# The first chunk of c1 moved behind D's products, W0's first pieces loaded behind W1, and the first window of x selected on TensorE

### Which function is being tuned?

```python
base = curr = inputs                  # (512, 40, 16): batch b, field, d
for Wk, bk in zip([W0, W1, W2], [b0, b1, b2]):
    z = einsum('bid,bjd->bdij', base, curr)
    curr = einsum('bdij,ijh->bhd', z, Wk) + bk[None, :, None]   # (512, 100, 16)
    logit.append(curr)
out = sum(concatenate(logit, axis=1), axis=-1) @ lin_w + lin_b  # (512, 1)
```

### What was edited?

Chunk 0's window x_b is no longer loaded: two selection matmuls make it, half by half, and VectorE forms chunk 0 from them after both halves of x have been split. W0's first two pieces are loaded behind W1, their high and low parts made later, and c1's chunk 0 stands behind all of D's groups on TensorE. The passes of a chunk come in another order, high by z_high, high by z_low, low by z_high, and each waits for its own operand alone. The matmuls of zeros are 10 instead of 14, the constant is made and copied earlier, and some stores of D change between the queues of SyncE and ScalarE.

```diff
--- before.py
+++ after.py
@@ -52,7 +52,7 @@
 
 LOW_AT = 64
 SW = 128 + C - 1
-WARM = 14
+WARM = 10
 OR = 4
 ON = B // OR
 E_AT = 0
@@ -115,7 +115,7 @@
         c1_ps = [ctx.enter_context(nc.psum_tensor(f"c1_ps{i}", [128, N], fp32)) for i in range(2)]
         q_ps = [ctx.enter_context(nc.psum_tensor(f"q_ps{i}", [128, N], fp32)) for i in range(2)]
 
-        sel_ps = (q_ps[0], c1_ps[1])
+        sel_ps = (c1_ps[0],) + (c1_ps[1], q_ps[0]) * (SELECTED // 2 + 1)
         warm_ps = q_ps[1][:, 0:B]
         v_ps = q_ps[1][:, 0:J]
         vt_ps = q_ps[1][0:J, B:B + DR]
@@ -126,12 +126,14 @@
         d_dram = nc.dram_tensor("d_dram", [DR, DW * J], fp32, kind="Internal")
 
         xb_loaded = [sem(f"xb_loaded{c}") for c in range(C)]
-        xa_first, xb_first = sem("xa_first"), sem("xb_first")
+        xa_first = sem("xa_first")
         xa_loaded = [sem(f"xa_loaded{i}") for i in range(2)]
         w0_loaded = [sem(f"w0_loaded{i}") for i in range(len(WC_CUTS) - 1)]
         w1_loaded = [sem(f"w1_loaded{i}") for i in range(len(W1_CUTS) - 1)]
         w2_loaded = [sem(f"w2_loaded{i}") for i in range(VP)]
-        small_loaded, selected = sem("small_loaded"), sem("selected")
+        small_loaded = sem("small_loaded")
+        selected, selected_first = sem("selected"), sem("selected_first")
+        formed_first = sem("formed_first")
         d_stored = sem("d_stored")
         dpair_loaded = [sem(f"dpair_loaded{i}") for i in range(len(WQ_CUTS) - 1)]
         out_stored = sem("out_stored")
@@ -202,12 +204,12 @@
             load_first_xa(0, xa_first)
             load_first_xa(1, xa_loaded[0])
             sp.dma_start(small_sb[:, :], small).then_inc(small_loaded, 16)
-            load_w0(0)
             for i in range(VP):
                 load_w2(i)
-            load_w0(1)
             for i in W1_ORDER:
                 load_w1(i)
+            load_w0(0)
+            load_w0(1)
             load_w0(2)
             load_w0(3)
             for c in range(SELECTED + 1, C):
@@ -217,10 +219,11 @@
             sp.wait_ge(dgroup_copied, 3)
             store_d(sp, 0, LEFT, 0, 2 * GI, (0, DB))
             store_d(sp, 1, LEFT + UPPER_AT[0], 0, 2 * GI, (DR - DB, DR))
+            store_d(sp, 0, LEFT + F, 0, RIGHT, (32, DR))
+            store_d(sp, 1, LEFT - 2 * GI, 0, 2 * GI, (0, 32))
             sp.wait_ge(dgroup_copied_dve, 1)
             store_d(sp, 0, LEFT + 2 * GI, 2 * GI, GI, (0, DB))
             store_d(sp, 1, LEFT + UPPER_AT[2], 2 * GI, GI, (DR - DB, DR))
-            store_d(sp, 1, 0, 3 * GI - (LEFT - 2 * GI), LEFT - 2 * GI, (0, 32))
             sp.wait_ge(dgroup_copied, 4)
             store_d(sp, 0, LEFT + 3 * GI, 3 * GI, GI, (4, 4 + DB))
             store_d(sp, 1, LEFT + UPPER_AT[3], 3 * GI, GI, (10, 10 + DB))
@@ -253,11 +256,11 @@
 
                 u, c = divmod(m, C)
                 dve.wait_ge(xa_loaded[u % 2], it * 16 + 16 * (u // 2 + 1))
-                if 0 < m <= SELECTED:
+                if m <= SELECTED:
                     dve.wait_ge(selected, m)
-                    x_b = sel_ps[m % 2][0:K, :]
+                    x_b = sel_ps[m][0:K, :]
                 else:
-                    dve.wait_ge(xb_loaded[c], it * 32 + 16 * (u + 1 if c == 0 or c > SELECTED else u))
+                    dve.wait_ge(xb_loaded[c], it * 32 + 16 * (u + 1 if c > SELECTED else u))
                     x_b = xb_z[0:K, c, :]
                 nc.vector.tensor_tensor(xb_z[0:K, c, :], x_a[0:K, u % 2, :], x_b, ALU.mult).then_inc(z_done, 1)
 
@@ -283,11 +286,10 @@
                 nc.vector.tensor_tensor(prod[:, cols], q_ps[1][0:J, cols], c1_sb[1][:, cols],
                                         ALU.mult).then_inc(last_done, 1)
 
-            def form_first(h, xa_half, xb_half):
+            def form_first(h):
                 cols = slice(h * B, (h + 1) * B)
-                dve.wait_ge(xa_half, 16)
-                dve.wait_ge(xb_half, 16)
-                return nc.vector.tensor_tensor(xb_z[0:K, 0, cols], x_a[0:K, 0, cols], xb_z[0:K, 0, cols], ALU.mult)
+                dve.wait_ge(selected_first, h + 1)
+                return nc.vector.tensor_tensor(xb_z[0:K, 0, cols], x_a[0:K, 0, cols], sel_ps[0][0:K, cols], ALU.mult)
 
             def split_x(h):
                 cols = slice(h * B, (h + 1) * B)
@@ -321,23 +323,24 @@
                     if m > C:
                         split(it, m - 1)
 
-            form_first(0, xa_first, xb_first)
             split_x(0)
-            form_first(1, xa_loaded[0], xb_loaded[0]).then_inc(z_done, 1)
             split_x(1)
-            split(0, 0)
+            form_first(0).then_inc(formed_first, 1)
+            form_first(1).then_inc(z_done, 1)
             form(0, 1)
             form(0, 2)
+            split(0, 0)
+            form(0, 3)
             split(0, 1)
+            form(0, 4)
             split(0, 2)
-            form(0, 3)
-            form(0, 4)
-            form(0, 5)
             copy_d(2)
             split(0, 3)
+            form(0, 5)
+            split(0, 4)
             form(0, 6)
-            for m in range(4, C):
-                split(0, m)
+            split(0, 5)
+            split(0, 6)
             first_weights(0)
             first_weights(1)
             products(0, C, 2 * C)
@@ -385,44 +388,41 @@
                 nc.scalar.activation(chunks(wc_high, WC_CUTS[i], WC_CUTS[i + 1]),
                                      w0_sides[0:K, WC_CUTS[i]:WC_CUTS[i + 1], 0, :], ACT.Copy).then_inc(wc_highs, 1)
 
-            def load_first_xb(h, loaded):
-                cols = slice(h * B, (h + 1) * B)
-                act.dma_start(xb_z[:, 0, cols], xw[0:128, cols]).then_inc(loaded, 16)
-
             def round_xa(h, loaded):
                 cols = slice(h * B, (h + 1) * B)
                 act.wait_ge(loaded, 16)
                 nc.scalar.activation(x_split[0:K, cols], x_a[0:K, 0, cols], ACT.Copy).then_inc(xa_high, 1)
 
-            load_first_xb(0, xb_first)
-            load_first_xb(1, xb_loaded[0])
             round_xa(0, xa_first)
             round_xa(1, xa_loaded[0])
             act.wait_ge(small_loaded, 16)
             nc.scalar.activation(select_r[:, :], select_sb, ACT.Copy).then_inc(select_rounded, 1)
+            act.wait_ge(formed_first, 1)
             round_high(0, 0)
-            cast_w0(0)
+            act.wait_ge(const_done, 1)
+            nc.scalar.activation(const_sb[:, :], const_ps, ACT.Identity, bias=linb,
+                                 scale=float(D)).then_inc(const_copied, 1)
             round_high(0, 1)
-            round_high(0, 2)
             act.wait_ge(v_multiplied, 1)
             nc.scalar.activation(v_rows[:, :], v_ps, ACT.Copy).then_inc(v_rows_copied, 1)
-            act.wait_ge(const_done, 1)
+            round_high(0, 2)
             act.wait_ge(v_turned, 1)
             nc.scalar.activation(v_sb[:, :], vt_ps, ACT.Copy).then_inc(v_copied, 1)
-            nc.scalar.activation(const_sb[:, :], const_ps, ACT.Identity, bias=linb,
-                                 scale=float(D)).then_inc(const_copied, 1)
-            cast_w0(1)
             copy_d(4)
             copy_d(0)
             copy_d(1)
-            act.wait_ge(dgroup_copied, 3)
-            store_d(act, 0, LEFT + F, 0, RIGHT, (32, DR))
-            store_d(act, 1, LEFT - 2 * GI, 0, 2 * GI, (0, 32))
             round_high(0, 3)
+            cast_w0(0)
             copy_d(3)
+            cast_w0(1)
+            act.wait_ge(dgroup_copied_dve, 1)
+            store_d(act, 1, 0, 3 * GI - (LEFT - 2 * GI), LEFT - 2 * GI, (0, 32))
+            round_high(0, 4)
             cast_w0(2)
             cast_w0(3)
-            for m in range(4, BODY):
+            round_high(0, 5)
+            round_high(0, 6)
+            for m in range(C, BODY):
                 if m == GATHER_AT:
                     act.wait_ge(equals_cleared, 1)
                     act.wait_ge(d_stored, 16 * DS)
@@ -467,8 +467,8 @@
                                         chunks(wc_high, c0, c1).bitcast(fp32), ALU.subtract).then_inc(wc_ready, 1)
 
             sum_w0(0)
+            sum_w0(1)
             low_w0(0)
-            sum_w0(1)
             low_w0(1)
             sum_w0(2)
             sum_w0(3)
@@ -489,20 +489,19 @@
 
         @block.tensor
         def _(pe):
-            def chunk_products(ps, high, low, m):
+            def chunk_pass(ps, w, z, m, first, last):
 
                 c, slot = m % C, m % SLOTS
-                for k, (w, z) in enumerate(((high, z_high), (low, z_high), (high, z_low))):
-                    for h in range(2):
-                        last = nc.tensor.matmul(ps[0:J, h * B:(h + 1) * B], w[0:K, c * J:(c + 1) * J],
-                                                z[0:K, slot, h * B:(h + 1) * B],
-                                                start=(c == 0 and k == 0), stop=(c == C - 1 and k == 2))
-                return last
+                for h in range(2):
+                    end = nc.tensor.matmul(ps[0:J, h * B:(h + 1) * B], w[0:K, c * J:(c + 1) * J],
```

(58 more changed lines are left out.)

### Where does the old version spend its time?

The page is one execution under the profiler, slowest core; times in us unless marked ns, Lnnn a source line. Parts: engine busy times, 40 slices in busy tenths (PEclk is TensorE's granted clock), DMA queues, the critical chain, the costliest instruction groups (busy, mean ns, idle before and its releaser), DMA issues.

```text
span 179.1 us, 2565 instructions
## 1 busy us (share of the span) xinstructions
PE 173.1 (97%) x800; PEld 118.0 (66%) x800; DVE 153.1 (85%) x141; ACT 72.9 (41%) x80; POOL 11.9 (7%) x20
## 2 busy tenths in 40 slices
PE   6799998999999999999999999999999999999995
PEld 1264665767777777777777777777777777777772
DVE  0799966299999999999999999999999999995012
ACT  2554900064643364426442654255424641450020
POOL 3251804000000000000000000000000000000000
DMA  5999844999879577847794778577857760000000
GB/s 159 400 413 399 268 111 115 407 419 408 264 236 328 140 231 231 327 141 231 231 328 138 225 232 264 188 220 226 284 171 225 232 202 0 0 0 4 0 0 0
DMA packets 12668, 37.59 MB, mean 210 GB/s; under 512 B 2548, under 2 KB 3668, under 8 KB 12660
## 3 DMA queue, kind: packets, MB, share of 16 engines
q1 hardware_dynamic: 11408, 36.39, 61.2%
q10 hardware_dynamic: 1252, 1.09, 2.3%
HBM read 36.40 MB, written 1.07 MB: 209 GB/s over the span
## 4 chain that ended last, share of the span: by engine, by line
PE 85%; DMA 6%; DVE 4%; SPq 2%; issue 1%; ACT 0%; DVEq 0%
PE q_ps L497 42%; PE c_ps L497 39%; DMA x_a<-xa 3%; DVE xb_z L262 2%; DMA pair_sb<-d_dram 1%; SPq L172 1%; DMA d_dram<-w_d 1%; PE q_ps L562 1%; PE q_ps L506 1%; PE c_ps L541 1%; SPq L166 1%; PE c_ps L636 1%; PE q_ps L541 1%; PE c_ps L640 0%; DVE w_post L283 0%
## 5 line engine op out<-in xcount | busy, mean ns | idle before, releaser
L366 ACT ACTIVATE z_high<-xb_z 126x1024 fp32r<-126x1024 f32 x56 | 59.2, 1061 | 81.6 <-DVE xb_z L262 77.6
L269 DVE TENSOR_TENSOR z_low<-xb_z,z_high 126x1024 fp32r<-126x1024 f32 x56 | 68.7, 1231 | 0.5 <-ACT z_high L366 0.4
L262 DVE TENSOR_TENSOR xb_z<-x_a,xb_z 126x1024 f32<-126x1024 f32 x50 | 61.3, 1226 | 3.7 <-DMA xb_z<-xw 3.7
L497 PE MATMUL c_ps<-z_high,wc_high 126*101 126x512 f32 x112 | 35.4, 397 | 0.3 <-DVE z_low L269 0.3
L497 PE MATMUL c_ps<-z_high,wc_low 126*101 126x512 f32 x112 | 35.0, 394 | 0.0
L497 PE MATMUL c_ps<-z_low,wc_high 126*101 126x512 f32 x112 | 35.0, 394 | 0.0
L497 PE MATMUL q_ps<-z_high,wq_high 126*101 126x512 f32 x108 | 34.0, 396 | 0.9 <-DVE wq_low L312 0.9
L497 PE MATMUL q_ps<-z_high,wq_low 126*101 126x512 f32 x108 | 33.8, 394 | 0.0
L497 PE MATMUL q_ps<-z_low,wq_high 126*101 126x512 f32 x108 | 33.7, 393 | 0.0
L497 PEld LDWEIGHTS c_ps<-z_high,wc_high 126*101 126x101 f32 x112 | 18.2, 165 | 8.8 <-ACT z_high L366 1.0
L497 PEld LDWEIGHTS c_ps<-z_high,wc_low 126*101 126x101 f32 x112 | 18.5, 165 | 7.5
(11 more groups left out here) (58 smaller groups left out, 61.5 us busy)
## 6 DMA issues: line engine op xcount, KB each, us to landing
xb_z<-xw SPq DMA_DIRECT2D x50, 512.0 KB, 4.4
x_a<-xa SPq DMA_DIRECT2D x7, 512.0 KB, 5.1
w_post<-w1x SPq DMA_DIRECT2D x4, 512.0 KB, 8.7
w_d<-w2h SPq DMA_DIRECT2D x4, 404.0 KB, 6.3
pair_sb<-w_pairs SPq DMA_DIRECT2D x3, 202.0 KB, 9.9
xb_z<-xw ACTq DMA_DIRECT2D x2, 256.0 KB, 4.6
x_a<-xa SPq DMA_DIRECT2D x2, 256.0 KB, 4.7
d_dram<-w_d SPq DMA_DIRECT2D x2, 189.4 KB, 3.7
```

The source lines that it names most:

```text
L262: nc.vector.tensor_tensor(xb_z[0:K, c, :], x_a[0:K, u % 2, :], x_b, ALU.mult).then_inc(z_done, 1)
L269: nc.vector.tensor_tensor(z_low[0:K, m % SLOTS, :], xb_z[0:K, c, :], z_high[0:K, m % SLOTS, :].bitcast(fp32), ALU.subtract).then_inc(low_d ...
L366: nc.scalar.activation(z_high[0:K, m % SLOTS, :], xb_z[0:K, m % C, :], ACT.Copy).then_inc(high_done, 1)
L497: last = nc.tensor.matmul(ps[0:J, h * B:(h + 1) * B], w[0:K, c * J:(c + 1) * J], z[0:K, slot, h * B:(h + 1) * B], start=(c == 0 and k == 0 ...
```

### How fast was the old version?

| what | value |
|---|---|
| median of 3 runs (lowest to highest) | 180.6 us (180.23 to 180.7) |
| the profiled execution's own time; its span | 180.91 us; 179.1 us |
| TensorE busy / VectorE / ScalarE / GpSimd | 173.1 / 153.1 / 72.9 / 11.9 us |
| chain that ended last | PE 85%, DMA 6%, DVE 4% |
| GB/s in the first five slices of 4.48 us | 159, 400, 413, 399, 268 |
| xb_z<-xw on ScalarE's queue | 2 loads of 256 KB, 4.6 us to landing |
| matmuls of zeros (L550) | 14, 5.5 us busy |
| granted TensorE clock | 1.00 in every stretch |

### What did the forecast say?

The bound was taken to be the chain ending at the first q matmul: c1's chunks, ending near 27.9 us, replace the gathers and start q 0.6 to 1.3 us earlier than 28.55, giving 179.7 us, range 178.7 to 180.6.

### What happened to the run time?

Change in run time: +0.56%.

The changed kernel takes 181.47 us (181.33 to 181.74), against 180.52 us before in the same session: ratio 1.0056, 95% interval 1.0036 to 1.0075. It is slower by 0.95 us; 179.7 us and faster was forecast. The traced execution took 181.38 us, with a span of 179.6 us.

The account below looks back on a forecast made before the run.

Parts of the forecast that it names:

- from q's start the end follows: From the first q matmul TensorE runs nearly without a gap, so whatever moves that start moves the kernel's end.
- c1's chunks end at 27.9: On TensorE before q: chunk 0 ends near 19.5 us, six chunks of 1.4 us end near 27.9, setting q's start.
- Two terms of that sum: Before c1's chunk 0: W0's first piece lands near 15.5 us; GpSimd's two sums take 0.83 and 1.46 us.
- W0's first low part: On GpSimd, before c1's chunk 0: takes 1.27 us after the two sums and ends near 19.0 us.
- that D's gathers could go when D's stores are done: Before q: gathers follow D's stores, move up 1.3 to 2 us and would let q start near 26.5 us.
- D comes 2 us sooner: D's products: some 0.8 MB less ahead of W2 and W1; TensorE free at about 16.5 instead of 18.56 us.
- the reordered passes count as nothing: In the chunk passes on TensorE: their new order was counted as no gain or loss.
- the stores come 1.3 to 2 us earlier: Behind D's products: D's copies, stores and gathers all move up by 1.3 to 2 us.
- The rival named for a slower outcome: W0 a microsecond later, or TensorE slow in D and chunks: q near 29.4 us, kernel 181.4 us; slower chance 0.16.

### Why was the prediction wrong?

The changed kernel took 181.47 us against 180.52 before, and 179.7 was forecast: GpSimd, which now gets all of W0 late, held the buffer into which D is gathered until 24.75 us, and so held the gathers 1.4 us longer than D's stores did.

**What it rested on.** With less loaded ahead of it, D would come sooner, and its gathers would no longer set the start of the first q matmul; the seven c1 chunks, with chunk 0 now behind D, would, at 27.9 us instead of 28.55.

**Right: from q's start the end follows.** q began at 28.55 us before and at 29.36 after, and the span from there to the end was 150.55 and 150.24 us.

**Right, in part by luck: c1's chunks end at 27.9.** They ended at 28.05. Two terms of that sum were off and cancelled. W0's first piece was summed from 16.54 us, not 15.5; but GpSimd's two sums took 0.36 and 0.54 us where 0.83 and 1.46 had been read from the kernel before, so W0's first low part, which c1's first chunk needs, was there at 19.0, as forecast.

**Wrong, and the main cause: that D's gathers could go when D's stores are done.** The gathers write into pair_sb, the buffer that holds W0, and so wait for GpSimd to finish all of W0's four pieces. The prediction counted GpSimd's work up to the first low part and asked only when c1 could start; it did not ask when GpSimd would be through. With W0's first pieces loaded behind W1 and their parts made after that, GpSimd had all four pieces to do from 16.54 us and was busy, but for 0.18 us, until 24.53; before, it was done with two of the four by 15.04 and with all by 22.03. The wait for D's stores ended at 23.4 us; the small memset in pair_sb, which GpSimd makes when it is done with W0 and for which the gathers wait (its gate), held them to 24.79, and TensorE stood 1.32 us idle between c1 and q.

What shows it: with a buffer of its own for the gathered D, and no gate behind W0, the kernel took 179.82 us, 1.65 less, and q followed c1 without a wait. With the gate about 1.0 us later it took 182.14 us, 0.67 more; the same delay in the kernel before cost nothing (180.49 us). With W0's first two pieces loaded, cast and subtracted at the old places, chunk 0 still behind D, it took 179.78 us. So where this gate does not bind, the rest of the change brings 0.65 to 0.75 us against the kernel before in the same sessions (180.47 and 180.53 us). That both times lie near the forecast of 179.7 does not bear out each of its terms, as the late load of W0 is undone in the second.

**Which half of the late W0 it was.** With only the two loads put back it took 181.22 us, spread from 180.01 to 181.76: GpSimd then waited over 5 us for ScalarE's first high part, which the change has put behind D's copies. The late load and the late cast both delay GpSimd, and undoing the load leaves the late cast; the cast was not put back alone.

**Wrong, without effect on the time: D comes 2 us sooner.** About 0.8 MB less ahead of W2 and W1, at 400 to 413 GB/s, was to free TensorE of D at 16.5 us. Its first c1 matmul behind D began at 17.54, where it had been 18.56, so D came 1.0 us sooner. The DMA engines did not keep their rate: from 4 to 6 us they moved 245 GB/s, 362 before. And the 0.3 MB of W0 bought nothing of it: with its two loads back ahead of W2 and W1, VectorE copied its group of D at 16.77 us (16.61 with the casts back too), against 16.81 with the late load. In those two runs DMA moved 317 and 308 GB/s from 4 to 6 us; why the rate is lower with the late load was not tested.

**Wrong, and in the change's favour: the reordered passes count as nothing.** The gathers left 1.16 us later than before (24.79 against 23.63), but q started only 0.81 later. Before, q's first matmul waited for the low part of its weights:

```profile
28.12 0.37 DVE L312 TENSOR_TENSOR wq_low<-pair_sb,wq_high 126x202 fp32r<-126x202 f32 x1
...
28.55 0.71 PE L497 MATMUL q_ps<-z_high,wq_high 126*101 126x512 f32 x2 [0.86 <-DVE wq_low L312]
```

After, the first two passes need the high part alone, and q started at 29.36 us, while VectorE had only begun that subtraction, at 29.34.

**Wrong, and smaller: the stores come 1.3 to 2 us earlier.** VectorE's copy of a D group began at 16.81 us instead of 18.03, and the last store was issued at 19.26 instead of 21.37. But the wait for them ended at 23.4, only some 0.2 us ahead of before. The DMA traffic of the changed kernel from 21.2 to 24.3 us, in 40 equal slices, shows when the last of it moved:

```profile
GB/s 52 26 26 26 0 0 0 0 0 0 0 0 0 26 0 0 26 0 26 0 0 0 0 0 0 0 0 0 0 0 0 0 0 0 0 0 0 0 0 0
```

Nearly all had been moved by 21.5 us, and three more slices with a little traffic, the last near 22.6, came ahead of the signal at 23.4. With W0's load and casts at the old places the wait for the stores ended at 22.6. Why a few packets trail stays open. By an estimate this would have cost little without GpSimd's gate: gathers that leave at 23.4 us let q start about 4.6 us later (24.79 to 29.36 in this trace), near 28.0, just when c1 is done.

**The rival named for a slower outcome** was W0 landing a microsecond late, or TensorE still at its slow rate, with q at 29.4 and 181.4 us. Its numbers were met, but by coincidence: W0 did land 1 us later than assumed, yet c1 ended on time, and TensorE had a granted clock of 1.00 in every stretch, with D's 505-column matmuls at 0.59 us and c1's chunks at about 1.40 us each, as before.

### What carries over to other kernels?

When a load is moved back, follow its buffer as well as its data: list everyone who waits for that memory to be free, and add up the work of the engine that frees it to its end, not to the first result that someone needs. Ask also what the move buys: here D came no sooner for it. A wait that did not show in the profile before (here one with under 1.4 us of slack) can become the one that binds, and a delay put on it in both kernels shows the slack at once. Where two engines' durations depend on who starts first, take the price of an operation from rows of either order and give the chain a range.

### What did the hardware show that was not expected?

The same sum on GpSimd (126x202, float32, both inputs and output in SBUF) took 0.54 us when it started 0.03 us ahead of a VectorE subtraction with two SBUF inputs, and 1.59 us when it started 0.02 us behind one. VectorE's subtraction took 1.59 us in the first case and 1.22 in the second. So 0.05 us of order went with a q start 1.09 us later (28.96 instead of 27.87) between two executions of one kernel, the changed one with W0's first two pieces loaded at the old places, of 180.96 and 180.01 us; that the whole spread of its ten executions, 180.01 to 181.76, comes from it was not shown. The changed kernel shows the same: of GpSimd's eight operations on W0, the four that started while such a VectorE operation with two SBUF inputs was running took 1.38 to 1.56 us, and the four others 0.36 to 0.57. The Trainium skill, "SBUF — State Buffer", section "Who interferes with whom", states that a VectorE instruction with two SBUF inputs contends with a GpSimd instruction that reads SBUF, and also: "Issue order, not op shape, decides who blocks." The traces of those two executions agree: whichever of the two starts first keeps its short time, 0.54 or 1.22 us, and the other is the one drawn out.
